# Feed-forward units laid out by place in block, and the gated tile quantised with two-byte products and a minimum

## The chip, the cores and the metric

The kernel runs on one core of a Trainium2 chip. The metric is the device time of one execution in microseconds; the kernel before took 2683.18 us, the median of three runs (2679.95 to 2685.53).

## What is computed

A transformer block on 2048 tokens (4 x 512) of width 512, with 6404 context rows (4 x 1601). The context is taken as one sequence: every token of all four batches attends to all 6404 rows, with 16 heads of 32.

```python
q, k, v = fq_sym(q), fq_sym(k), fq_sym(v)          # int8 grids with a scale per row or per column
attn = fq_unsigned(softmax(q @ k.T))               # 255 levels per row
x = x + (attn @ v) @ Wp + bp

def mx_quant(x):                                   # blocks of 32 along the contraction axis
    xb = x.reshape(s[:-1] + (s[-1] // 32, 32))
    amax = max(abs(xb), axis=-1)
    scale = exp2(floor(log2(amax)) - 6)
    return clip(round(xb / scale), -128, 127) * scale
def mx_linear(x, W, b):
    return bf16_round(mx_quant(x) @ mx_quant(W).T + b)
h = mx_layernorm(layernorm(x))                     # 512 wide
h = gelu(mx_linear(h, W1, b1))                     # 2048 units
x = x + bf16_round(residual + mx_linear(h, W2, b2))
```

The change bears on the second `mx_linear`: its input, the gated tile of 2048 units per token, is quantised in 64 blocks of 32 units, and so are the rows of W2.

## The kernel before

Three functions follow each other on the core. `prepare` (up to about 530 us) walks over 51 tiles of 128 context rows and 16 tiles of 128 tokens: PE turns a tile, projects it to keys and values, VectorE scales and rounds them, ScalarE and GpSimd split the keys into three bf16 parts, PE turns those, and SP stores them. Beside this run the weights of the feed-forward layers in eight pieces of 128 x 2048: SP loads a piece (`load_piece`), VectorE finds each block's power of two (`powers`), rounds to bytes (`weight_bytes`) and widens to bf16 values (`weight_values`, L642), PE turns them, ScalarE copies them out and SP stores them to `w1_dram` or `w2_dram`. Pieces 0 to 3 are W1, four rows of it on a partition; pieces 4 to 7 are W2, whose 2048 columns lie along the free axis. A piece has one of its steps at every context tile, by `piece_at(t, delay)`. The biases b1, b2 and bp (2048 + 512 + 512) are split into three bf16 parts in four steps at tiles 4, 6, 8 and 10 (`split_bias`, L576 to L584); SP stores them after `b_ready`.

`attention` (to about 2388 us) does scores, exponentials, quantisation and the product with the values, row by row. The change does not touch it.

`finish` works on 16 tiles of 128 tokens in steps of two, with a lead: the projection of a tile comes three steps ahead of its gated part. Each engine runs its own hand-written order, and the engines meet in semaphores only.
- PE, per tile: turns the heads (L1201), projects (L1210, L1214), turns the hidden tile (L1222), four banks of the first product (`up`, L1231 and L1234), turns the gated tile (`down`, L1245, which waits for `gq_ready`) and makes the output product (L1248, L1252), which waits for ScalarE's copy of the turned tile.
- ScalarE: copies of the turned heads (L1281), hidden tile (L1296), gated tile (L1316) and output (L1323), the banks of `up` (L1304), gelu (L1308), the residual (L1288) and square roots (L1327).
- VectorE: `quantise_gated`, `quantise_hidden`, the sum of output and residual (L1395), the sum with the projection and its moments (L1403 to L1414), and for every second tile the statistics (`small`, L1428 to L1433), which stand inside `quantise_gated` behind the reduction and wait for a root from ScalarE.
- GpSimd: the last sum (L1189). SP: loads and stores.

`quantise` is used for the hidden and the gated tile alike: the largest magnitude of each block (L1355), maximum with a floor (L1358), the exponent's bits (L1359), the inverse power (L1360), a fused product to int8 (L1361) and a fused product back to bf16 (L1364). The gated tile is `g`, two buffers of 128 x 2048 bf16; unit number o = 32 b + k is place k of block b, and the 32 members of a block lie side by side. VectorE's instructions that depend on one another are separated by a wait on `steps_sem` (`Steps.then_wait`).

## Time and profile before

| | us |
|---|---|
| median of three runs | 2683.18 (2679.95 to 2685.53) |
| span of the profiled execution | 2674.4 |
| VectorE busy in it | 2475.5 |
| PE busy | 2214.1 |
| ScalarE busy | 2010.5 |
| GpSimd busy | 1427.8 |

Times in the rows are in microseconds from the start of the span unless marked ns; DVE is VectorE, ACT ScalarE, POOL GpSimd, PE the matmul engine. In a timeline row stand start, duration, engine, line, operation, output and inputs, shape and count, and in brackets the idle time of that engine just ahead with what ended it; a row without brackets followed without a marked idle time. In a row of a group stand the busy time in all, the mean of one in ns, and the idle time ahead of the group.

### The profile page before, as it was taken

The numbers are of one execution on the slowest core, as the hardware profiler recorded it, in microseconds if no ns is written. First come the engines' busy times: TensorE is split into PE (matmuls) and PEld (weight loads), VectorE is DVE, ScalarE is ACT, GpSimd is POOL, SyncE is SP. The second block draws the span as 40 slices with busy tenths as digits, with TensorE's granted clock in tenths as the row PEclk, the third lists the DMA queues.
The fourth block names the chain that finished last, engine by engine and source line by source line (L and its number), as shares of the span: only waits on it lengthen the run. The fifth ranks groups of instructions, "written<-read, shape, count | busy, mean of one in ns | idle before, by whom it ended". The sixth has DMA issues, their size and how long they took to land. (4 is left out here: it accounts for less than half of the span.)

```text
span 2674.4 us, 53048 instructions
## 1 busy us (share of the span) xinstructions
PE 2214.1 (83%) x20036; PEld 1184.3 (44%) x20036; DVE 2475.5 (93%) x3614; ACT 2010.5 (75%) x1862; POOL 1427.8 (53%) x1863
## 2 busy tenths in 40 slices
PE   8899999788887887778887788877877888878886
PEld 4454455334444444444444444444444444444443
DVE  6998757699999999999999999999999999958997
ACT  4455444378888888888888888888888888865654
POOL 2432223145667676676766667676676766540001
PEclk9999999967778888887878877788778777779999
DMA  7566554599999999999999999999999999990000
GB/s 229 144 158 139 109 119 106 131 193 178 198 184 200 208 175 208 198 191 190 204 203 176 207 202 188 190 198 202 182 202 196 187 201 174 188 216 30 16 21 24
DMA packets 1406581, 445.80 MB, mean 167 GB/s; under 512 B 1337444, under 2 KB 1377892, under 8 KB 1405224
## 3 DMA queue, kind: packets, MB, share of 16 engines
q1 hardware_dynamic: 1391288, 402.62, 80.6%
q10 hardware_dynamic: 15120, 41.05, 5.7%
q8 instruction: 87, 1.43, 0.2%
q14 instruction: 86, 0.70, 0.1%
HBM read 80.70 MB, written 44.12 MB: 47 GB/s over the span
## 5 line engine op out<-in xcount | busy, mean ns | idle before, releaser
L914 DVE TENSOR_SCALAR_CACHE_REDUCE arena<-a_ps_s 128x1281 f32<-128x1281 f32 (+1 forms) x1280 | 1823.7, 1487 | 14.3 <-PE a_ps_s L854 7.7
L961 ACT ACTIVATE arena<-arena,a_bias,a_row_scale 128x3328 uint8<-128x3328 f32 (+1 forms) x512 | 1560.5, 3049 | 231.3 <-POOL a_bias L1026 231.1
L854 PE MATMUL a_ps_s<-arena,q_rep 96*128 96x512 bf16 (+2 forms) x3840 | 1201.8, 434 | 346.2 <-DVE arena L914 317.0
L854 PEld LDWEIGHTS a_ps_s<-arena,q_rep 96*128 (+1 forms) x3840 | 310.3, 108 | 780.1 <-DVE arena L914 451.4
L867 PEld LDWEIGHTS a_ps_o<-v_head,a_nT 128*128 128x128 f16 x13056 | 525.9, 102 | 255.1 <-issue 140.8
L867 PE MATMUL a_ps_o<-v_head,a_nT 128*128 128x32 f16 x13056 | 514.6, 182 | 19.5 <-POOL a_nT L1034 18.2
L1033 POOL CAST a_nT<-arena 128x1664 int16<-128x1664 uint8 x256 | 402.2, 1571 | 201.9 <-DMA arena<-arena 200.3
L1034 POOL CAST a_nT<-arena 128x1664 int16<-128x1664 uint8 x256 | 403.6, 1577 | 0.0
L1022 POOL TENSOR_SCALAR a_row_max<-a_row_max,a_part_max 128x1 f32<-128x1 f32 x256 | 92.5, 361 | 347.3 <-DVE arena L914 340.6
L376 POOL TENSOR_TENSOR p_rest<-p_kq,p_parts 128x512 f32<-128x512 f32 (+1 forms) x51 | 75.2, 1475 | 287.7 <-ACT p_parts L486 287.7
L406 PE MATMUL p_ps_k<-p_wkv,p_ctxT 128*128 128x512 f32 (+1 forms) x408 | 186.1, 599 | 0.0
L406 PE MATMUL p_ps_v<-p_wkv,p_ctxT 128*128 128x512 f32 (+1 forms) x408 | 183.4, 592 | 0.0
L486 ACT ACTIVATE p_parts<-p_kq 128x512 bf16<-128x512 f32 (+1 forms) x51 | 32.1, 630 | 175.4 <-DVE p_kq L600 90.1
L1189 POOL TENSOR_TENSOR f_o<-arena,f_y 128x512 f32<-128x512 f32 x16 | 18.5, 1155 | 264.2 <-DVE f_y L1395 264.2
L406 PEld LDWEIGHTS p_ps_v<-p_wkv,p_ctxT 128*128 128x128 f32 (+1 forms) x408 | 76.7, 188 | 98.4 <-issue 98.4
L406 PEld LDWEIGHTS p_ps_k<-p_wkv,p_ctxT 128*128 128x128 f32 (+1 forms) x408 | 73.8, 191 | 75.5 <-issue 75.5
L914 DVE DVE_READ_ACCUMULATOR arena<-a_ps_s 128x1 f32 x1280 | 105.5, 82 | 0.0
L1018 POOL TENSOR_SCALAR a_row_max<-a_part_max 128x1 f32<-128x1 f32 x256 | 94.9, 371 | 15.0 <-DVE arena L914 14.2
L379 POOL TENSOR_TENSOR p_parts<-p_rest,p_parts 128x512 bf16<-128x512 f32 (+1 forms) x51 | 82.0, 1607 | 37.7 <-ACT p_parts L491 37.7
L1064 POOL TENSOR_SCALAR v_head<-a_late_v 128x256 f16<-128x256 f32 x84 | 96.6, 1150 | 7.1
L590 DVE TENSOR_TENSOR p_kf<-p_ps_k,p_bkv 128x512 f32<-128x512 f32 (+1 forms) x51 | 35.2, 689 | 67.5 <-PE p_ps_k L406 66.9
L961 ACT ACTIVATION_READ_ACCUMULATOR arena<-arena,a_bias,a_row_scale 128x1 f32 x512 | 95.6, 187 | 0.0
(151 smaller groups left out, 1923.0 us busy)
## 6 DMA issues: line engine op xcount, KB each, us to landing
k_parts_transposed<-arena SPq DMA_DIRECT2D x25, 768.0 KB, 6.6
values<-arena SPq DMA_DIRECT2D x51, 256.0 KB, 6.6
p_ctx<-in_ctx_dram SPq DMA_DIRECT2D x25, 512.0 KB, 5.0
arena<-k_parts_transposed ACTq DMA_DIRECT2D x42, 240.1 KB, 4.3
arena<-in_L_ffn_W_dram SPq DMA_DIRECT2D x8, 1024.0 KB, 8.0
arena<-k_parts_transposed ACTq DMA_DIRECT2D x42, 160.1 KB, 3.6
a_late_v<-values ACTq DMA_DIRECT2D x21, 288.0 KB, 4.3
a_late_v<-values ACTq DMA_DIRECT2D x21, 256.0 KB, 4.3
```

What stands on the lines that cost most here:

```text
L376: nc.gpsimd.tensor_tensor(rest1[0:r, :], kq[0:r, :], parts[0:r, 0, :], ALU.subtract).then_inc(rest_ready, 1)
L379: nc.gpsimd.tensor_tensor(parts[0:r, 2, :], rest1[0:r, :], parts[0:r, 1, :], ALU.subtract).then_inc(lo_ready, 1)
L406: last = nc.tensor.matmul(out, ctxT[:, i % 2, j, 0:r], weights[:, j], start=(j == 0), stop=(j == CC - 1))
L854: last = nc.tensor.matmul(ps_s[:, b, n0:n0 + w], q, k_parts[0:3 * HD, slot, start[c] + n0:start[c] + n0 + w], start=True, stop=True)
L867: last = nc.tensor.matmul(ps_o[:, u, 0:HD], nT[:, u, j, :], v_head[:, v_slot, j, :], start=(j == 0), stop=(j == KT - 1))
L914: nc.vector.tensor_scalar(s_row[:, u, start[c]:start[c] + size[c]], ps_s[:, (u + c) % 2, 0:size[c]], 1.0, None, ALU.mult, ALU.max, accum_o ...
L961: nc.scalar.activation(out, s_row[:, u, keys_of_half[half]], ACT.Exp, scale=row_scale[:, u, 0:1], bias=bias[:, u:u + 1], accum_out=zsum[:, ...
L1018: nc.gpsimd.tensor_scalar(m, part_max[:, u, 0:1], part_max[:, u, 1:2], part_max[:, u, 2:3], ALU.max, ALU.max).then_inc(three_done, 1)
L1022: nc.gpsimd.tensor_scalar(m, m, part_max[:, u, 3:4], part_max[:, u, 4:5], ALU.max, ALU.max).then_inc(row_max_ready, 1)
L1033: nc.gpsimd.tensor_copy(low_T[u], bytes_T[:, u, :, 0])
L1034: nc.gpsimd.tensor_copy(high_T[u], bytes_T[:, u, :, 1]).then_inc(unpacked, 1)
L1064: nc.gpsimd.tensor_scalar(v_head[:, h % 2, tiles, :], some, ROUND, ROUND, ALU.add, ALU.subtract).then_inc(v_rounded, 1)
```

## The change

Unit o = 32 b + k moves to position 64 k + b, so that the places lie outside and the 64 blocks inside. For that, `load_piece` fetches W1's rows in another order, with two DMAs of 64 partitions each for a piece; `split_bias` writes b1 reordered, with the rest of the bias copied by instructions of its own; `weight_values` writes W2's pieces (4 to 7) reordered. In `finish`, `quantise_gated` no longer calls `quantise`: the reduction reads a block's members 64 elements apart; its result and the two factors are bf16 tiles of 128 x 64, made by four operations on 16-bit integers or bf16; the tile is multiplied by `up_by` into int16, bounded by 127 and turned to bf16 in place, and multiplied by `down_by` into `gq`. The factors are repeated over the 32 places and contiguous over the 64 blocks. The hidden tile's quantisation stays as it was.

```diff
@@ -107,6 +107,8 @@
     PIECE = 2048
     PIECES = 2 * F * C // P // PIECE
     B = PIECE // MX
+    BLOCKS = F // MX
+    assert 2 * BLOCKS == P and PIECE == F
     HALF_Q = QT // 2
 
 
@@ -255,9 +257,11 @@
                 if n >= 2:
                     sp.wait_ge(w_bytes, n - 1)
                 if n < PIECES // 2:
-                    rows_of = A.w1[n * (PIECE // C) * P:(n + 1) * (PIECE // C) * P, :]
-                    sp.dma_start(w[n % 2].rearrange("p (i c) -> p i c", c=C),
-                                 rows_of.rearrange("(i p) c -> p i c", p=P)).then_inc(w_loaded[n % 2], 16)
+                    units = A.w1.rearrange("(b k) c -> b k c", k=MX)
+                    for half in range(2):
+                        lo = 2 * n * (PIECE // C) + half
+                        sp.dma_start(w[n % 2][half * BLOCKS:(half + 1) * BLOCKS].rearrange("p (i c) -> p i c", c=C),
+                                     units[:, lo:lo + 2 * (PIECE // C) - 1:2, :]).then_inc(w_loaded[n % 2], 16)
                 else:
                     i = n - PIECES // 2
                     sp.dma_start(w[n % 2], A.w2[i * P:(i + 1) * P, :]).then_inc(w_loaded[n % 2], 16)
@@ -321,7 +325,7 @@
                 if g == 2:
                     load_x(0)
                 if g == BIAS_STEP // 2 + 4:
-                    sp.wait_ge(b_ready, 1)
+                    sp.wait_ge(b_ready, 2)
                     sp.dma_start(bias_dram, b_parts).then_inc(b_stored, 16)
                 if g >= 1:
                     store_keys(g - 1)
@@ -569,19 +573,29 @@
         def _(dve):
             steps = Steps(dve, steps_sem)
 
+            def by_unit(part):
+                return part[:, 0:F].rearrange("p (k b) -> p b k", b=BLOCKS)
+
+            def by_block(part):
+                return part[:, 0:F].rearrange("p (b k) -> p b k", k=MX)
+
             def split_bias(step):
 
                 if step == 0:
                     dve.wait_ge(bias_loaded, 48)
                     steps.then_wait(nc.vector.tensor_copy(mid, bias))
                 if step == 1:
-                    nc.vector.tensor_copy(b_parts[0:1, :], mid[0:1, :])
+                    nc.vector.tensor_copy(by_unit(b_parts[0:1]), by_block(mid[0:1]))
+                    nc.vector.tensor_copy(b_parts[0:1, F:], mid[0:1, F:])
                     steps.then_wait(nc.vector.tensor_tensor(bias, bias, mid, ALU.subtract))
                 if step == 2:
                     steps.then_wait(nc.vector.tensor_copy(mid, bias))
-                    nc.vector.tensor_copy(b_parts[32:33, :], mid[32:33, :])
+                    nc.vector.tensor_copy(by_unit(b_parts[32:33]), by_block(mid[32:33]))
+                    nc.vector.tensor_copy(b_parts[32:33, F:], mid[32:33, F:])
                 if step == 3:
-                    nc.vector.tensor_tensor(b_parts[64:65, :], bias[64:65, :], mid[64:65, :],
+                    nc.vector.tensor_tensor(by_unit(b_parts[64:65]), by_block(bias[64:65]), by_block(mid[64:65]),
+                                            ALU.subtract).then_inc(b_ready, 1)
+                    nc.vector.tensor_tensor(b_parts[64:65, F:], bias[64:65, F:], mid[64:65, F:],
                                             ALU.subtract).then_inc(b_ready, 1)
 
             def split(t):
@@ -623,7 +637,7 @@
             blocks = lambda ap: ap.rearrange("p (b k) -> p b k", k=MX)
 
             def powers(n):
-                dve.wait_ge(w_loaded[n % 2], n // 2 * 16 + 16)
+                dve.wait_ge(w_loaded[n % 2], sum(32 if m < PIECES // 2 else 16 for m in range(n % 2, n + 1, 2)))
                 steps.then_wait(nc.vector.tensor_reduce(power[:], blocks(w[n % 2]), AX.X, ALU.max,
                                                         apply_absolute_value=True))
                 steps.then_wait(nc.vector.tensor_tensor(power[:], power[:], floor[:], ALU.max))
@@ -639,7 +653,8 @@
             def weight_values(n):
                 dve.wait_ge(w_bytes, n + 1)
                 after_first(dve, w_turned, 2 * n)
-                nc.vector.scalar_tensor_tensor(blocks(wi), blocks(wq8), 1.0 / 64.0, over(power[:], MX),
+                out = blocks(wi) if n < PIECES // 2 else wi.rearrange("p (k b) -> p b k", b=BLOCKS)
+                nc.vector.scalar_tensor_tensor(out, blocks(wq8), 1.0 / 64.0, over(power[:], MX),
                                                ALU.mult, ALU.mult).then_inc(wi_ready, 1)
                 dve.wait_ge(wi_ready, n + 1)
 
@@ -1120,11 +1135,13 @@
         h8 = ph.sb("h8", [P, C], I8)
         hq = ph.sb("hq", [P, 2, C], BF16)
         hT = ph.sb("hT", [P, 2, CC, P], BF16)
-        floor, exponent = ph.sb("floor", [P, BF]), ph.sb("exponent", [P, BF], I32)
-        power, inverse = ph.sb("power", [P, BF]), ph.sb("inverse", [P, BF])
+        floor, exponent = ph.sb("floor", [P, BC]), ph.sb("exponent", [P, BC], I32)
+        power, inverse = ph.sb("power", [P, BC]), ph.sb("inverse", [P, BC])
+        floor_b, exponent_b = ph.sb("floor_b", [P, BF], BF16), ph.sb("exponent_b", [P, BF], I16)
+        most, down_by, up_by = (ph.sb(n, [P, BF], BF16) for n in ("most", "down_by", "up_by"))
         ones = ph.sb("ones", [BIAS_ROWS, P], BF16)
         g = ph.sb("g", [P, 2, F], BF16)
-        g8 = ph.sb("g8", [P, F], I8)
+        g16 = ph.sb("g16", [P, F], I16)
         gq = ph.sb("gq", [P, 2, F], BF16)
         yc = ph.sb("yc", [P, 2, C], BF16)
         y = ph.sb("y", [P, 2, C], BF16)
@@ -1209,7 +1226,7 @@
                 for j in range(CC):
                     nc.tensor.matmul(ps_p[:], aT[:, k % 2, j, :], wp[:, j, :], start=(j == 0), stop=False)
                 if k == 0:
-                    pe.wait_ge(set_up, 6)
+                    pe.wait_ge(set_up, 8)
                     pe.wait_ge(parts_loaded, 16)
                 nc.tensor.matmul(ps_p[:], ones[:], parts[:, F + C:F + 2 * C], start=False, stop=True).then_inc(p_ready, 1)
 
@@ -1370,8 +1387,25 @@
                         meanwhile()
                     return
                 dve.wait_ge(g_ready, t + 1)
-                quantise(g[:, t % 2, :], g8[:], gq[:, t % 2, :], BF,
-                         lambda: after_first(dve, gT_ready, 2 * (t - 1)), meanwhile).then_inc(gq_ready, 1)
+                units = lambda ap: ap.rearrange("p (k b) -> p k b", b=BF)
+                across = lambda ap: ap.unsqueeze(1).to_broadcast([P, MX, BF])
+                steps.then_wait(nc.vector.tensor_reduce(most[:], g[:, t % 2, :].rearrange("p (k b) -> p b k", b=BF), AX.X,
+                                                        ALU.max, apply_absolute_value=True))
+                if meanwhile:
+                    meanwhile()
+                steps.then_wait(nc.vector.tensor_tensor(most[:], most[:], floor_b[:], ALU.max))
+                steps.then_wait(nc.vector.tensor_tensor(most[:].bitcast(I16), most[:].bitcast(I16), exponent_b[:],
+                                                        ALU.bitwise_and))
+                steps.then_wait(nc.vector.tensor_scalar(up_by[:].bitcast(I16), most[:].bitcast(I16), -1.0,
+                                                        float(0x7F80 + (5 << 7)), ALU.mult, ALU.add))
+                nc.vector.tensor_scalar(down_by[:].bitcast(I16), most[:].bitcast(I16), 1.0, float(-(6 << 7)),
+                                        ALU.mult, ALU.add).then_inc(steps_sem, 1)
+                steps.value += 1
+                steps.then_wait(nc.vector.tensor_tensor(units(g16[:]), units(g[:, t % 2, :]), across(up_by[:]), ALU.mult))
+                steps.then_wait(nc.vector.tensor_scalar(g16[:].bitcast(BF16), g16[:], 127.0, None, ALU.min))
+                after_first(dve, gT_ready, 2 * (t - 1))
+                nc.vector.tensor_tensor(units(gq[:, t % 2, :]), units(g16[:].bitcast(BF16)), across(down_by[:]),
+                                        ALU.mult).then_inc(gq_ready, 1)
                 dve.wait_ge(gq_ready, t + 1)
 
             def quantise_hidden(k):
@@ -1439,7 +1473,9 @@
             nc.vector.memset(floor[:], MX_FLOOR).then_inc(set_up, 1)
             nc.vector.memset(exponent[:], 0x7F800000).then_inc(set_up, 1)
             nc.vector.memset(ones[:], 1.0).then_inc(set_up, 1)
-            dve.wait_ge(set_up, 6)
+            nc.vector.memset(floor_b[:], MX_FLOOR).then_inc(set_up, 1)
+            nc.vector.memset(exponent_b[:], 0x7F80).then_inc(set_up, 1)
+            dve.wait_ge(set_up, 8)
             for n in STEPS:
                 x_tiles, r_tiles, h_tiles, g_tiles = (tiles_of(n + lead) for lead in (LEAD, 2, 1, 0))
                 for s in range(2):
```

## Rows read from the trace of the kernel before

**Rows 1.** The page's first part: busy time, share and instructions of each engine.

```profile
PE 2214.1 (83%) x20036; PEld 1184.3 (44%) x20036; DVE 2475.5 (93%) x3614; ACT 2010.5 (75%) x1862; POOL 1427.8 (53%) x1863
```

**Rows 2.** Stretches: window, length, busy us (instructions) of PE, PEld, DVE, ACT, POOL, clock, DMA, GB/s.

```profile
100.00:200.00 100.00, 94.95 (x401) 49.50 (x399) 94.42 (x133) 52.98 (x76) 37.90 (x24) 0.98 0.61 153
200.00:300.00 100.00, 93.15 (x411) 48.18 (x410) 83.07 (x129) 49.75 (x75) 29.76 (x19) 1.00 0.53 121
2520.00:2540.00 20.00, 17.19 (x100) 8.75 (x99) 18.97 (x36) 14.21 (x18) 1.16 (x1) 1.00 0.03 13
```

**Rows 3.** Timeline of VectorE, last stage: the reductions of gated tiles 6 and 8.

```profile
2526.45 2.28 DVE L1355 TENSOR_REDUCE f_power<-f_g 128x64 f32<-128x2048 bf16 x1
...
2557.29 2.28 DVE L1355 TENSOR_REDUCE f_power<-f_g 128x64 f32<-128x2048 bf16 x1
```

**Rows 4.** Timeline of PE, last stage: output products of tiles 0 and 8, one `up`.

```profile
2444.81 3.63 PE L1252 MATMUL f_ps_y<-arena 128*128 128x512 bf16 x16 [0.45 <-ACT arena L1316]
...
2557.75 0.39 PE L1231 MATMUL f_ps_u<-arena,f_ones 96*128 96x512 bf16 x1 [0.95 <-ACT f_hT L1296]
...
2568.97 3.63 PE L1252 MATMUL f_ps_y<-arena 128*128 128x512 bf16 x16 [1.51 <-ACT arena L1316]
```

**Rows 5.** Timeline of PE at the end: gated tiles 10 and 15.

```profile
2597.00 1.89 PE L1245 MATMUL f_ps_g<-ident,f_gq 128*128 128x128 bf16 x16 [4.13 <-DVE f_gq L1364]
...
2599.20 5.43 PE L1252 MATMUL f_ps_y<-arena 128*128 128x512 bf16 x16
...
2662.12 1.89 PE L1245 MATMUL f_ps_g<-ident,f_gq 128*128 128x128 bf16 x16 [3.21 <-DVE f_gq L1364]
```

**Rows 6.** Timeline of ScalarE at the end: copies of the turned tiles 10 and 12.

```profile
2598.12 1.94 ACT L1316 ACTIVATE arena<-f_ps_g 128x1024 bf16<-128x1024 bf16 x2
...
2627.93 1.94 ACT L1316 ACTIVATE arena<-f_ps_g 128x1024 bf16<-128x1024 bf16 x2 [0.90 <-PE f_ps_g L1245]
```

**Rows 7.** Timeline of VectorE at tile 12: the statistics behind the reduction.

```profile
2620.26 0.18 DVE L1428 RECIPROCAL f_rec<-f_root 128x4 f32<-128x4 f32 x1 [1.78 <-ACT f_root L1327]
```

**Rows 8.** Groups by line and shape, VectorE, 2380 us to the end.

```profile
L1361 DVE SCALAR_TENSOR_TENSOR f_g<-f_g,f_inverse 128x2048 int8<-128x2048 bf16 x16 | 36.7, 2293 | 0.5
...
L1355 DVE TENSOR_REDUCE f_power<-f_g 128x64 f32<-128x2048 bf16 x16 | 36.3, 2268 | 2.2 <-ACT f_g L1308 2.2
...
L1395 DVE TENSOR_TENSOR f_y<-f_yc,arena 128x512 bf16<-128x512 bf16 x16 | 6.8, 425 | 8.3 <-ACT f_yc L1323 7.8
...
L1359 DVE TENSOR_TENSOR f_power<-f_power,f_exponent 128x64 int32<-128x64 int32 x16 | 3.6, 225 | 0.5
```

**Rows 9.** Timeline of VectorE, first stage: the idle times, the bias split.

```profile
56.87 0.69 DVE L590 TENSOR_TENSOR p_kf<-p_ps_k,p_bkv 128x512 f32<-128x512 f32 x1 [1.90 <-PE p_ps_k L406]
...
72.17 1.90 DVE L578 COPY arena<-arena 1x3072 bf16<-1x3072 bf16 x1
...
110.52 4.20 DVE L584 TENSOR_TENSOR arena<-arena 1x3072 bf16<-1x3072 f32 x1
...
131.60 0.69 DVE L590 TENSOR_TENSOR p_kf<-p_ps_k,p_bkv 128x512 f32<-128x512 f32 x1 [1.58 <-PE p_ps_k L406]
```

**Rows 10.** Timeline of PE, first stage: its waits for the keys' parts.

```profile
78.51 0.83 PE L436 MATMUL p_ps_t<-ident,p_parts 128*128 128x128 bf16 x12 [1.90 <-POOL p_parts L379]
...
124.69 1.36 PE L436 MATMUL p_ps_t<-ident,p_parts 128*128 128x128 bf16 x12 [4.89 <-POOL p_parts L379]
```

**Rows 11.** Groups by line and shape, VectorE, to 560 us.

```profile
L642 DVE SCALAR_TENSOR_TENSOR arena<-arena,p_power 128x2048 bf16<-128x2048 int8 x8 | 26.0, 3245 | 0.0
...
L741 DVE TENSOR_SCALAR scales<-scales 128x256 f32<-128x256 f32 x1 | 0.3, 296 | 0.0
```

**Rows 12.** Timeline of ScalarE, first stage: L517 before and after tile 26.

```profile
156.48 1.32 ACT L517 ACTIVATE arena<-p_ps_t 128x1024 bf16<-128x1024 bf16 x1
...
302.65 1.02 ACT L517 ACTIVATE arena<-p_ps_t 128x1024 bf16<-128x1024 bf16 x1
```

**Rows 13.** The page's groups: GpSimd's last sum.

```profile
L1189 POOL TENSOR_TENSOR f_o<-arena,f_y 128x512 f32<-128x512 f32 x16 | 18.5, 1155 | 264.2 <-DVE f_y L1395 264.2
```

## The prediction, made before the result was known

> **What bounds the kernel now.** I read the page's busy shares first [rows 1]: VectorE is busy 2475.5 us of 2674.4 and PE 2214.1. Such a share is a mean over three stages, and the change touches the first (up to about 530 us) and the last (from about 2388 us) and nothing in attention between them. So the next view was the table of stretches [rows 2]. In the last stage VectorE is busy 18.97 of 20 us and PE 17.19 of 20, so both look full. In the first, VectorE is busy 94.42 us of 100 at 100 to 200 us, and 83.07 in the next 100.
>
> Which of two full engines sets the pace is told by the timelines. VectorE starts the reduction of gated tile 6 at 2526.45 and that of tile 8 at 2557.29 [rows 3]: 30.84 us for two tiles, with no idle time marked in between. PE starts the output product (L1252) of tile 0 at 2444.81 and of tile 8 at 2568.97 [rows 4]: 124.16 us for eight tiles, 31.04 for two. What PE waits for there is ScalarE: 1.51 us for the copy of the turned tile (L1316), 0.95 us for the copy of the hidden tile (L1296). That loop, PE to ScalarE to PE, has no VectorE instruction in it, and it is 0.2 us per two tiles longer than VectorE's own work. So **in the steady part a shorter VectorE buys nothing**, and a VectorE over 0.1 us per tile longer takes over at once. That asymmetry governs all that follows.
>
> At the end, once there are no more projections, PE does wait for VectorE: 4.13 and 3.21 us ahead of the turning of tiles 10 and 15 [rows 5] (tile 12 has a like one), and after the first wait its product takes 5.43 us where 3.63 is usual.
>
> **The change in the last stage, per gated tile.** Removed are one reduction (2268 ns), three small operations (225 each) and two fused ones (2293 each) [rows 8]: 7.53 us. For the price of the new ones, the rate is (2293-225)/(2048-64) = 1.04 ns an element, and the fixed part 225-64x1.04 = 158 ns. The one all-two-byte two-operand row, 512 elements in 425 ns, has (425-158)/512 = 0.52 ns an element, twice that rate [rows 8].
> - Two products, all two-byte, inner run of 64 contiguous: 158+2048x0.52 = 1.22 us each. Their int16 result has no row; if it loses the double rate they cost 2.29 each.
> - The minimum, one operand. A one-operand row of four-byte elements, 296 ns for 256, has 0.54 ns an element [rows 11]. Two-byte elements are half as wide: 0.69 us at best, 1.22 if the width brings nothing. I take 0.69, because one operand at four bytes already has the double rate. The Trainium skill (VectorE: DVE Perf Modes, the perf-mode tier table) gives 693 ns for such an operation of 2048 elements, and the sum would be the same by it.
> - Four small operations of 64 elements: at most 225 each, 0.90; at least 158 each, 0.63. I take 0.90.
> - The reduction, 2048 elements, now read **128 bytes apart**, since the 32 members of a block lie 64 elements from each other. This is the disputed term.
>
> Without the reduction that is 4.03 us, so old and new are equal at a reduction of 3.50 us.
>
> The price of a hop of 128 bytes is in no row. The floor is 2.27 us, as now. It isn't below that, because a reduction of two-byte elements shows one element per 1.04 ns. For the ceiling I take the slowest elementwise rate of the stage, GpSimd's 1155 ns for 512 [rows 13], 2.26 ns an element: 4.62 us. Between them lie two rows. VectorE's operation on elements eight bytes apart is the 296 ns row, at full rate [rows 11]. ScalarE's copy L517 takes 1.32 us while it writes two-byte elements four bytes apart, and 1.02 us later on where it writes them side by side [rows 12]: a hop can cost, there 0.29 ns an element. Here the hop is 16 and 32 times as long as in those rows, so I put the value nearer to the ceiling, at 0.70 ns an element extra: **3.70 us**, which makes the tile 3.70+4.03-7.53 = 0.20 us longer. The Trainium skill (Vector Engine (DVE) Microarchitecture Reference, 5.2 Measured stream behaviour on trn2) speaks against the change: a port keeps its full rate only where its elements come in runs of at least two adjacent four-byte words, and a source that hops at every element took 1.73 ns a column; as an estimate 2048 of those are 3.5 us, and the sum by it would lie within 0.2 us per tile of mine. The 296 ns row, with four-byte words eight bytes apart, does not show that cost.
>
> What 0.20 us more does: VectorE, with 0.1 us to spare per tile, sets the pace. The 11 reductions up to tile 10's gated bytes, for which PE already waits, bring 11x0.20 = 2.2 us. At tile 12 VectorE idles 1.78 us for a root from ScalarE after its reduction [rows 7]; the longer reduction (+1.43) hides there, and what follows is 1.2 us shorter, of which ScalarE can use the 0.90 us for which it waits [rows 6]. Tiles 13 and 14 follow ScalarE's gelu. The last tile adds its 0.20. Together **+1.5 us**.
>
> **The change in the first stage.** VectorE is without idle time until 131.60 us [rows 9] from 57 us on, and PE waits through GpSimd for its keys twice there: 1.90 and 4.89 us [rows 10]. What VectorE gets more of before 124 us, PE gets as delay, and PE is the bound afterwards. The bias split lies in that stretch: two copies of 3072 elements on one partition (the first 1.90 us; the second is like it) and a subtraction, 4.20 us [rows 9]. Each becomes two instructions, the first of which writes 2048 elements 128 bytes apart. At the same 0.70 ns: 3x(1.43+0.16) = **+4.8 us**. With a free hop it is three times the fixed 0.16, and up to 1.6 us if the copies lose their packed rate; at the ceiling, 3x(2.35+0.16) = 7.5.
>
> The second half of the weights (four of the eight pieces) is written with the same hop, L642, now 3245 ns [rows 11]: 4x1.43 = 5.7 us. VectorE has 17 us of 100 idle in the first stretch where they come [rows 2], so I count a third, **+2 us** (0 to 4).
>
> Edits at no cost: the first weights are fetched by two DMAs of 64 partitions instead of one of 128. SP issues four DMAs more, and the next context loads queue behind them, but these run three pairs of tiles ahead and a piece some tiles ahead of its use. The bias's store waits for two increments instead of one; behind it on SP's queue stand only stores and later loads. Two more memsets come while PE's first projection of the last stage is still ahead, and PE's wait for eight increments instead of six stands behind that projection. Turning, products and output work on permuted units in the same number of instructions.
>
> **Sum.** 1.5+4.8+2 = +8.3 us on the profiled execution, whose span is 2674.4; the median of the runs, 2683.18, is 8.8 above that span, and I add the difference to the median: **2691.5 us**, for this case alone 2687 to 2698.
>
> **Rivals.**
> - *The hop is free.* For it: the 296 ns row. The tile is 1.23 us shorter. The steady part gives nothing. Tile 0 comes up to 0.3 us earlier, since ScalarE is then late itself. At tile 10 ScalarE starts its copy at 2598.12 [rows 6], 1.1 us after PE began to turn, with no idle time marked, so it was busy until then and the output product doesn't start earlier. Tile 12 gives ScalarE's 0.90, the last tile 1.23: 2.4 us in all, less 0.5 to 1.6 for the bias: 2681.8. Should PE keep its speed because its waits are shorter, the product of 5.43 us goes back to 3.63 and the turnings of 1.89 us are shorter: 2677.
> - *The hop costs about the ceiling* (slower, one mechanism). The tile is 4.62+4.03-7.53 = 1.12 us longer. It decides from a reduction of 3.6 us on, where VectorE's two tiles exceed 31.04. Then 11x1.12 = 12.3 at tile 10, less 0.6 at tile 12 (the idle 1.78 hides most of the 2.35), plus 1.1: 12.8; bias 7.5, weights 4: +24, 2707. Against it: no row of VectorE is that slow.
> - *The products don't get the double rate.* With int16 as their result, 2x1.07 = 2.1 us a tile back; with a free hop the tile is 0.9 longer: some +10, 2694.
>
> **How the numbers follow.** Forecast 0.38, free hop 0.28, ceiling 0.29, products 0.05. A difference of 0.2% (5.4 us) is about what a measurement can tell from none. Faster by more than that is the free hop with PE's speed kept: 0.13. Within it lie the rest of the free hop, 0.15, and the low end of the forecast, 0.12. Slower is the rest, 0.60. The range for 8 of 10 goes from the free hop's end to just over the ceiling: 2677 to 2709; for the likeliest sign alone, 2687 to 2709.
>
> **What would show it.** The reduction L1355 on the gated tile: 2.27, 3.7 or 4.6 us. The products at 1.22 and the minimum at 0.69. The strided bias copies and L642 longer by the same rate, and PE's wait near 124 us longer than 4.89 by the sum of the bias. The start of PE's output product at tile 8 minus tile 0: 124.2 if the reduction is under 3.6, more above. Waits ahead of tiles 10 and 15 shorter if the hop is free. The prediction is wrong if the reduction is 2.3 us and the time still falls by more than 6 us: then the steady part was VectorE's after all.

## The result, and the profile after

The changed kernel takes **2726.18 us** (median of 4 runs, 2723.17 to 2729.84) where the kernel before, run beside it, takes 2681.56: a ratio of **1.0177**, 95% interval 1.0156 to 1.0197, 45 us more. The forecast had the sign and a fifth of the size, and the time lies 17 us above the range.

I split the profiled span at two marks: PE's first score of attention, and VectorE's memset of `f_mv`, which opens the last stage.

| us | first stage, up to PE's first score | attention | last stage | span |
|---|---|---|---|---|
| before | 533.45 | 1856.39 | 284.56 | 2674.4 |
| after | 577.97 | 1859.75 | 283.48 | 2721.2 |
| difference | +44.52 | +3.36 | -1.08 | +46.8 |

Nearly all of it is in the first stage, for which I had +6.8. In the last stage, where the quantisation was rewritten, it is 1.1 us shorter.

Groups by line and shape of the changed kernel, VectorE, last stage (these answer to [rows 8]; here and below, three dots stand for lines left out):

```profile
L1392 DVE TENSOR_REDUCE f_most<-f_g 128x64 bf16<-128x2048 bf16 x16 | 58.4, 3650 | 3.7 <-ACT f_g L1325 3.7
L1407 DVE TENSOR_TENSOR f_gq<-f_g,f_down_by 128x2048 bf16<-128x2048 bf16 x16 | 19.6, 1225 | 0.5
L1404 DVE TENSOR_TENSOR f_g<-f_g,f_up_by 128x2048 int16<-128x2048 bf16 x16 | 19.5, 1218 | 0.0
L1405 DVE TENSOR_SCALAR f_g<-f_g 128x2048 bf16<-128x2048 int16 x16 | 11.1, 694 | 0.5
...
L1397 DVE TENSOR_TENSOR f_most<-f_most,f_exponent_b 128x64 int16<-128x64 int16 x16 | 3.1, 192 | 0.5
L1401 DVE TENSOR_SCALAR f_down_by<-f_most 128x64 int16<-128x64 int16 x16 | 2.9, 181 | 0.6
```

Reduction 3.65, products 1.22 and 1.23, minimum 0.69, the four small ones 0.74 together: 7.53 us a tile, which is the 7.53 of before. What the two-byte products save, the hopping reduction takes.

Groups of the same kernel up to 560 us: the eight pieces of the weights are one group, so its 6747 ns is a mean of four at 3.25 us and four at 10.24.

```profile
L657 DVE SCALAR_TENSOR_TENSOR arena<-arena,p_power 128x2048 bf16<-128x2048 int8 x8 | 54.0, 6747 | 0.0
...
L596 DVE TENSOR_TENSOR arena<-arena 1x2048 bf16<-1x2048 f32 x1 | 10.2, 10194 | 0.0
L588 DVE COPY arena<-arena 1x2048 bf16<-1x2048 bf16 x1 | 5.7, 5718 | 0.0
L593 DVE COPY arena<-arena 1x2048 bf16<-1x2048 bf16 x1 | 5.6, 5610 | 0.0
```

Timeline of its VectorE (start, length): the parts of the bias, then the second half of the weights. A write or a read "hops" where consecutive elements lie apart, here 128 bytes.

```profile
77.11 1.57 DVE L589 COPY arena<-arena 1x1024 bf16<-1x1024 bf16 x1
...
102.42 0.66 DVE L594 COPY arena<-arena 1x1024 bf16<-1x1024 bf16 x1
...
128.97 1.45 DVE L598 TENSOR_TENSOR arena<-arena 1x1024 bf16<-1x1024 f32 x1
...
203.39 10.27 DVE L657 SCALAR_TENSOR_TENSOR arena<-arena,p_power 128x2048 bf16<-128x2048 int8 x1
...
249.54 10.24 DVE L657 SCALAR_TENSOR_TENSOR arena<-arena,p_power 128x2048 bf16<-128x2048 int8 x1
```

The bias's two copies and last subtraction take VectorE 5.72+1.57+5.61+0.66+10.19+1.45 = 25.20 us, where before they took 1.90+1.79+4.20 = 7.89: **+17.3**, not +4.8. (Each second instruction starts some 0.4 us before the first has ended, so the queue grows by about 16.1.) The weights' four pieces take 4x(10.24-3.25) = **+28.0**, not 5.7. Together 45.3, or 44.1 without the overlap, and 44.5 arrive at the first score.

Timeline of GpSimd over the first of those pieces, and of PE behind it and at the end of the stage (in brackets what the engine waited for):

```profile
202.89 1.59 POOL L380 TENSOR_TENSOR p_rest<-p_kq,p_parts 128x512 f32<-128x512 f32 x1 [4.17 <-ACT p_parts L490]
205.23 8.94 POOL L383 TENSOR_TENSOR p_parts<-p_rest,p_parts 128x512 bf16<-128x512 f32 x1 [0.74 <-ACT p_parts L495]
```

```profile
140.39 1.44 PE L440 MATMUL p_ps_t<-ident,p_parts 128*128 128x128 bf16 x12 [9.87 <-POOL p_parts L383]
214.31 1.44 PE L440 MATMUL p_ps_t<-ident,p_parts 128*128 128x128 bf16 x12 [6.16 <-POOL p_parts L383]
215.54 1.06 PE L451 MATMUL p_ps_w<-ident,arena 128*128 128x128 bf16 x8
...
217.25 4.75 PE L410 MATMUL p_ps_k<-p_wkv,p_ctxT 128*128 128x512 f32 x8
...
225.26 0.83 PE L440 MATMUL p_ps_t<-ident,p_parts 128*128 128x128 bf16 x12
225.93 0.61 PE L451 MATMUL p_ps_w<-ident,arena 128*128 128x128 bf16 x8
...
226.83 3.60 PE L410 MATMUL p_ps_k<-p_wkv,p_ctxT 128*128 128x512 f32 x8
...
577.97 2.30 PE L869 MATMUL a_ps_s<-arena,q_rep 96*128 96x512 bf16 x6 [3.58 <-PEq L57]
```

The wait that was 4.89 us before [rows 10] is 9.87 at 140.39. At 214.31 stands a wait that before did not have: GpSimd's sum of the key's parts (L383), which takes 1.16 to 2.43 us elsewhere in that stretch, takes 8.94 and ends at 214.17, half a microsecond after VectorE's hopping piece. It does so at all four pieces (waits of 4.72 to 6.16 us), and PE's busy time between 200 and 400 us falls from 189.9 to 170.1 of 200. Before, then after (columns as in [rows 2]):

```profile
200.00:400.00 200.00, 189.94 (x799) 96.78 (x798) 144.76 (x237) 94.89 (x148) 57.66 (x39) 1.00 0.53 121
```

```profile
200.00:400.00 200.00, 170.12 (x705) 89.44 (x704) 162.41 (x215) 83.16 (x128) 77.89 (x32) 0.96 0.49 106
```

Behind each such wait there is a second cost. After the 6.16 us PE's turnings take 1.44 and 1.06 us and its product 4.75, where the same ones some 10 us later take 0.83, 0.61 and 3.60; the granted clock has a mean of 0.66 from 214.3 to 222.0 us, between PE's upper level (2.4 GHz, here 1.0) and its lower (1.2 GHz, 0.5), and is 1.00 in the 10 us behind. Up to the first score PE's waits for the keys' parts grow from 17.7 to 49.9 us, its other waits shrink by 1.3, and its busy time grows from 490.99 to 504.66 for the same matmuls, at a mean granted clock of 0.96 for 0.99: 32.2-1.3+13.7 = 44.6. So nearly a third of the delay is PE running slower, and VectorE's surplus doesn't reach PE microsecond for microsecond as a wait, though the totals are alike.

### The profile page after: what moved, and what is told of

The parts are those of the page before. It is cut to its first block and busy times, and to the rows that moved or that the text cites. A ratio compares the mean times of both kernels' runs of the same rounds, so it can differ in the third digit from the quotient of the medians.

```text
span 2721.2 us, 53089 instructions
## 1 busy us (share of the span) xinstructions
PE 2236.1 (82%) x20036; PEld 1194.6 (44%) x20036; DVE 2518.3 (93%) x3651; ACT 2009.3 (74%) x1862; POOL 1452.5 (53%) x1863
## 5 line engine op out<-in xcount | busy, mean ns | idle before, releaser
L383 POOL TENSOR_TENSOR p_parts<-p_rest,p_parts 128x512 bf16<-128x512 f32 (+1 forms) x51 | 108.3, 2124 | 37.7 <-ACT p_parts L495 37.7
```

What stands on the lines that cost most here:

```text
L383: nc.gpsimd.tensor_tensor(parts[0:r, 2, :], rest1[0:r, :], parts[0:r, 1, :], ALU.subtract).then_inc(lo_ready, 1)
```

## The experiments

**1. Which part costs what.** Three kernels put the old order of units back: in the weights' second half, in the bias, in both. Each leaves out a reordering on which the rest of the kernel counts, so its results are wrong; its other instructions are those of the changed kernel.

```diff
-                out = blocks(wi) if n < PIECES // 2 else wi.rearrange("p (k b) -> p b k", b=BLOCKS)
+                out = blocks(wi)                                         # w2_plain, both_plain
-                return part[:, 0:F].rearrange("p (k b) -> p b k", b=BLOCKS)
+                return part[:, 0:F].rearrange("p (b k) -> p b k", k=MX)  # bias_plain, both_plain
```

> W2's values are written side by side, in the old order of units; the reordering of W2 is left out. Theory W (two-byte elements written 128 bytes apart cost about 4.9 ns each on VectorE, and VectorE's surplus ahead of the keys becomes PE's delay): the four widened pieces fall from 10.24 us to 3.25, the first stage shortens by 4 x 7.0 = 28 us, the time is about 2699 us. Theory D (the two half loads of W1 and their queue delay the first stage): nothing changes, 2726. Theory H (most of the W2 writes is hidden, as the prediction counted): 2715 or more.

> b1's parts are written side by side, in the old order of units; the reordering of the bias is left out. Theory W: the two copies of 2048 elements fall from 5.7 and 5.6 us to under 2, the subtraction from 10.2 to about 3, the first stage shortens by about 16 to 17 us, the time is about 2709. Theory D: 2726. If the bias alone were the cause: 2682.

> Neither W2 nor b1 is reordered; W1's loads and the last stage are those of the changed kernel. Theory W: the first stage is as long as before (PE's first score at 533 to 535 us), the last stage as in the changed kernel (about 283.5 us against 284.6), the time within 3 us of before, 2681. Theory D: the first stage stays some us longer by the loads, 2690 or more. Theory L (the last stage has lost by the longer reduction): last stage over 287 us.

| | us | ratio to before, 95% | first score |
|---|---|---|---|
| w2_plain | 2697.69 | 1.0073 (1.0048 to 1.0098) | 550.52 |
| bias_plain | 2710.01 | 1.0108 (1.0078 to 1.0138) | 559.75 |
| both_plain | 2681.74 | 1.0007 (0.9988 to 1.0027) | 533.26 |

Theory W's times (2699, 2709, 2681) came out, and none of D, H and L. The bias alone brings 550.52-533.45 = 17.1 us of VectorE's 17.3, the weights alone 559.75-533.45 = 26.3 of 28.0. Kernels that keep the old order in both reach the first score between 530.65 and 533.45, so each difference holds to about 3 us. With both plain the time is that of before within 0.3%, so the loads in two halves, the two more increments and the whole new quantisation cost nothing that can be measured. The two ways by which the cost reaches PE differ. In bias_plain, timelines of VectorE, GpSimd and PE at the first hopping piece:

```profile
187.68 10.26 DVE L657 SCALAR_TENSOR_TENSOR arena<-arena,p_power 128x2048 bf16<-128x2048 int8 x1
```

```profile
189.51 8.95 POOL L383 TENSOR_TENSOR p_parts<-p_rest,p_parts 128x512 bf16<-128x512 f32 x1 [0.74 <-ACT p_parts L495]
```

```profile
198.61 1.44 PE L440 MATMUL p_ps_t<-ident,p_parts 128*128 128x128 bf16 x12 [6.18 <-POOL p_parts L383]
```

Here the piece holds GpSimd's sum up beside it. From both_plain to bias_plain, which differ in the pieces alone, PE's waits for the keys' parts grow by 17.9 us up to the first score (16.4 to 34.3) and its busy time by 8.8 (493.16 to 502.00). In w2_plain, GpSimd's timeline around the bias's subtraction on VectorE (119.40 to 129.57):

```profile
117.96 2.43 POOL L383 TENSOR_TENSOR p_parts<-p_rest,p_parts 128x512 bf16<-128x512 f32 x1 [0.74 <-ACT p_parts L495]
135.70 1.59 POOL L380 TENSOR_TENSOR p_rest<-p_kq,p_parts 128x512 f32<-128x512 f32 x1 [15.31 <-ACT p_parts L490]
```

GpSimd is not slow there but idle for 15.31 us: the next key stands behind the subtraction in VectorE's own queue.

**2. Is it the hop or the side on which it lies?** The same layout is made with the loops the other way round: the writes lie side by side, the reads hop.

```diff
-                return part[:, 0:F].rearrange("p (k b) -> p b k", b=BLOCKS)
+                return part[:, 0:F].rearrange("p (k b) -> p k b", b=BLOCKS)
...
-                return part[:, 0:F].rearrange("p (b k) -> p b k", k=MX)
+                return part[:, 0:F].rearrange("p (b k) -> p k b", k=MX)
...
-                out = blocks(wi) if n < PIECES // 2 else wi.rearrange("p (k b) -> p b k", b=BLOCKS)
-                nc.vector.scalar_tensor_tensor(out, blocks(wq8), 1.0 / 64.0, over(power[:], MX),
+                if n < PIECES // 2:
+                    out, bytes_in, factor = blocks(wi), blocks(wq8), over(power[:], MX)
+                else:
+                    out = wi.rearrange("p (k b) -> p k b", b=BLOCKS)
+                    bytes_in = wq8.rearrange("p (b k) -> p k b", k=MX)
+                    factor = power[:].unsqueeze(1).to_broadcast([P, MX, BLOCKS])
+                nc.vector.scalar_tensor_tensor(out, bytes_in, 1.0 / 64.0, factor,
```

> The same reordering, but each of the four instructions walks its output side by side and reads 64 bytes (bias, two-byte), 128 bytes (bias, four-byte) or 32 bytes (W2's bytes) apart; the values are the same. Theory W (the price is on the write): reads cost 0.7 ns an element, as in the reduction: W2's pieces 4.7 us (10.24), the copies 3 to 4, the subtraction 5; the time is both_plain plus 4 x 1.4 + 3 x 1.5 = 10 us, about 2691. Theory S (a hop costs the same on either side): 2726, with pieces of 10 us.

2689.49 us, ratio 1.0044 (1.0025 to 1.0063), first score at 544.26. Groups up to 560 us:

```profile
L662 DVE SCALAR_TENSOR_TENSOR arena<-arena,p_power 128x2048 bf16<-128x2048 int8 x8 | 32.0, 3998 | 0.0
...
L596 DVE TENSOR_TENSOR arena<-arena 1x2048 bf16<-1x2048 f32 x1 | 4.5, 4520 | 0.0
L588 DVE COPY arena<-arena 1x2048 bf16<-1x2048 bf16 x1 | 2.9, 2872 | 0.0
```

The eight pieces mean 4.00 us, so the four that hop take 2x4.00-3.25 = 4.75 instead of 10.24. The same elements in the same places cost less than half when the hop is read and not written: of the first stage's 44.5 us, 577.97-544.26 = 33.7 are gone. This is theory W again (2691); S would have left 2726. Width and distance change along with the side here, as bytes are now read 32 bytes apart, where two-byte elements were written 128 apart. The next run keeps them equal.

**3. The price of a hop by itself.** Behind the last output of the kernel before, 24 products and maxima of 128x2048 are added, for six distances, and timed in one execution; the hop is in the output or in one input, the elements have two or four bytes.

```diff
+            for b in (2, 4, 8, 16, 32, 64):
+                hop = lambda ap: ap.rearrange("p (k b) -> p b k", b=b)
+                run = lambda ap: ap.rearrange("p (b k) -> p b k", b=b)
+                a1, a2 = flat[:, 0:F], flat[:, F:2 * F]
+                steps.then_wait(nc.vector.tensor_tensor(hop(into[:, 0:F]), run(a1), run(a2), ALU.mult))
+                steps.then_wait(nc.vector.tensor_tensor(hop(into.bitcast(F32)), run(flat.bitcast(F32)), run(flat.bitcast(F32)), ALU.max))
+                steps.then_wait(nc.vector.tensor_tensor(run(into[:, 0:F]), hop(a1), run(a2), ALU.mult))
+                steps.then_wait(nc.vector.tensor_tensor(run(into.bitcast(F32)), hop(flat.bitcast(F32)), run(flat.bitcast(F32)), ALU.max))
```

> The kernel before, with 24 VectorE operations on 2048 elements of a dead tile behind its last one: for hops of 2, 4, 8, 16, 32 and 64 elements a write of two-byte elements, a write of four-byte elements, a read of two-byte and a read of four-byte elements, the other operands side by side. Its own time is of no interest. Theory P (a two-byte element written alone costs a whole read and write back of its word): two-byte writes cost about 4.9 ns an element at every hop of 4 bytes and up, four-byte writes 1.0 to 1.8 ns at any hop. Theory F (the distance costs): both cost 4.9 ns at 128 bytes and near 1.04 ns at 4 and 8 bytes. Reads under both: 1.04 ns at short hops, 1.7 at 128 bytes.

VectorE's timeline in the added part, in the order two-byte write, four-byte write, two-byte read, four-byte read (L1460 to L1463), for hops of 2 elements, the first and last of 4, the first and third of 8, and of 64:

```profile
2670.65 2.42 DVE L1460 TENSOR_TENSOR f_gq<-f_g 128x2048 bf16<-128x2048 bf16 x1
2673.11 3.09 DVE L1461 TENSOR_TENSOR f_gq<-f_g 128x2048 f32<-128x2048 f32 x1
2676.23 2.29 DVE L1462 TENSOR_TENSOR f_gq<-f_g 128x2048 bf16<-128x2048 bf16 x1
2678.56 2.29 DVE L1463 TENSOR_TENSOR f_gq<-f_g 128x2048 f32<-128x2048 f32 x1
2680.88 4.69 DVE L1460 TENSOR_TENSOR f_gq<-f_g 128x2048 bf16<-128x2048 bf16 x1
...
2691.76 3.79 DVE L1463 TENSOR_TENSOR f_gq<-f_g 128x2048 f32<-128x2048 f32 x1
2695.58 9.22 DVE L1460 TENSOR_TENSOR f_gq<-f_g 128x2048 bf16<-128x2048 bf16 x1
...
2708.72 3.75 DVE L1462 TENSOR_TENSOR f_gq<-f_g 128x2048 bf16<-128x2048 bf16 x1
...
2756.32 9.27 DVE L1460 TENSOR_TENSOR f_gq<-f_g 128x2048 bf16<-128x2048 bf16 x1
2765.62 3.62 DVE L1461 TENSOR_TENSOR f_gq<-f_g 128x2048 f32<-128x2048 f32 x1
2769.28 3.61 DVE L1462 TENSOR_TENSOR f_gq<-f_g 128x2048 bf16<-128x2048 bf16 x1
2772.92 3.63 DVE L1463 TENSOR_TENSOR f_gq<-f_g 128x2048 f32<-128x2048 f32 x1
```

A two-byte read that hops 128 bytes takes 3.61 us, a four-byte write over 256 bytes 3.62: one price, near the reduction's 3.65. A **two-byte write** takes 2.42 at 4 bytes, 4.69 at 8 and 8.72 to 9.27 from 16 on. For two-byte elements the cheapest hop isn't free either: with all operands side by side the product L1404 takes 1.22, and none of these less than 2.29. Neither theory as I put it is right: the cost isn't there at every hop, and it isn't the same for both widths. Side, width and distance all count.

The Trainium skill (SBUF — State Buffer, Specifications (TRN2)) states that full bandwidth wants at least two accesses to each 16-byte line. For the step up from 2.29 the reads agree: two-byte ones are at 2.29 us up to 8 bytes and at 3.75 at 16, four-byte ones at 2.29 at 8 and 3.79 at 16. The writes don't, as both already cost more at 8 bytes (4.69 and 3.09). Why a two-byte write costs so much more than a four-byte one stays open.

**4. Can the rest be hidden by its place?** In read_side 10.8 us remain in the first stage. The bias split moves from tile 4 to tile 32, in read_side and, alone, in the kernel before.

```diff
-    BIAS_STEP = 4
+    BIAS_STEP = 32
```

> As read_side, with the four steps of the bias at context tiles 32 to 38 instead of 4 to 10, where VectorE was busy 62 of 100 us. Theory W with the prediction's reading of the first stage (VectorE without slack before 124 us, PE the bound behind it): PE's waits near 78 and 124 us go, the first stage is about 10 to 14 us shorter than read_side's, 2677. Rival (what is gained early is lost again behind, since the waits there follow from PE): no change, 2689.

> The kernel before with its bias steps at tiles 32 to 38, and nothing else changed: says how much of read_side_late's and tree_late's gain belongs to this move. If the saturated stretch is the reason: 16.4 us of bias work leave it, PE's waits of 1.90 and 4.89 us go, 6 to 8 us less than before, 2673. If not: 2680.

2690.93 us (1.0054, 1.0032 to 1.0075) and 2681.69 (1.0023, 1.0007 to 1.0040): nothing is gained, where 10 to 14 and 6 to 8 us were expected at best. The early waits are gone and others stand at the new place: PE's waits for the keys' parts come to 19.0 us in before_late and 17.7 before, and to 26.2 in read_side_late and in read_side alike. PE's timeline of before_late:

```profile
341.69 1.22 PE L436 MATMUL p_ps_t<-ident,p_parts 128*128 128x128 bf16 x12 [4.63 <-ACT arena L518]
...
365.76 1.38 PE L436 MATMUL p_ps_t<-ident,p_parts 128*128 128x128 bf16 x12 [2.16 <-ACT arena L518]
...
417.86 0.84 PE L436 MATMUL p_ps_t<-ident,p_parts 128*128 128x128 bf16 x12 [2.20 <-ACT arena L518]
```

The bias's copy and subtraction at 333.86 to 338.07, ahead of the first of these waits, hold VectorE for 4.2 us. That VectorE is idle for a share of a stretch does not mean that the next key can wait so long.

**5. Is VectorE's time in the last stage worth anything?** Three kernels change the reduction alone. plain_reduce (both_plain, with the reduction over adjacent elements, which belong to different blocks) shortens it by 1.38 us a tile; tree_late (read_side_late, with the reduction as a sign clear and five maxima of halves) by 1.0, to 2.63; reduce_twice (both_plain) makes it a second time.

```diff
+# plain_reduce: the reduction's input
-                steps.then_wait(nc.vector.tensor_reduce(most[:], g[:, t % 2, :].rearrange("p (k b) -> p b k", b=BF), AX.X,
+                steps.then_wait(nc.vector.tensor_reduce(most[:], g[:, t % 2, :].rearrange("p (b k) -> p b k", k=MX), AX.X,
+# tree_late: in place of the reduction
+                steps.then_wait(nc.vector.tensor_scalar(g16[:], g[:, t % 2, :].bitcast(I16), 0x7FFF, None, ALU.bitwise_and))
+                n = F // 2
+                while n >= BF:
+                    out = most[:] if n == BF else g16[:, 0:n].bitcast(BF16)
+                    steps.then_wait(nc.vector.tensor_tensor(out, g16[:, 0:n].bitcast(BF16),
+                                                            g16[:, n:2 * n].bitcast(BF16), ALU.max))
+                    n //= 2
```

> As both_plain, and the gated tile's reduction reads 32 neighbours, 1.4 us shorter per tile (wrong members). If PE and ScalarE pace the steady part: output products of tiles 0 and 8 still 124.2 us apart, last stage 2 to 6 us shorter (about 280). If VectorE paces it: 16 x 1.4 = 22 us shorter.

> As read_side_late, and the gated tile's reduction replaced by clearing the signs (one operation of 2048 two-byte elements) and five maxima of halves, all side by side: 0.69+0.69+0.43+0.29+0.22+0.19 = 2.5 us instead of 3.65. If PE and ScalarE pace the steady part: 1.0 us at the last tile and as much at tile 12 at most, 2 to 4 us less than read_side_late. If VectorE paces it: 16 x 1.0 = 16 us less.

> As both_plain, with the gated tile's reduction done twice: 3.69 us more per tile. The prediction's asymmetry: VectorE's two tiles become 30.8 - 0.2 + 7.4 = 38 us, past PE's and ScalarE's 31.04, so tiles 0 and 8 lie about 152 us apart instead of 124.2 and the last stage is 11 x 3.69 + 3.69 less what tile 12 hides, some 40 us longer. If the last stage were paced elsewhere throughout: under 10 us longer.

The last stage in pieces, by the output products of tiles 0, 8 and 15:

| us | start to tile 0 | tile 0 to 8 | tile 8 to 15 | to the end | sum |
|---|---|---|---|---|---|
| before | 54.97 | 124.16 | 95.36 | 10.07 | 284.56 |
| after | 56.98 | 124.16 | 93.91 | 8.43 | 283.48 |
| both_plain | 57.34 | 124.15 | 94.00 | 8.42 | 283.91 |
| plain_reduce | 54.47 | 124.16 | 96.54 | 8.47 | 283.64 |
| read_side_late | 56.97 | 124.16 | 93.95 | 8.49 | 283.57 |
| tree_late | 54.61 | 124.16 | 96.09 | 8.40 | 283.26 |

Times: plain_reduce 2680.18 (1.0004, 0.999 to 1.0019), tree_late 2697.04 (1.009, 1.0067 to 1.0113), reduce_twice 2733.51 (1.0201, 1.0183 to 1.0219). Eight tiles take 124.16 us with a reduction of 2.27, 2.63 or 3.65: PE and ScalarE pace them. A reduction of 7.3 brings them to 152.23, where 152 was expected, and the stage is 54.6 longer than both_plain's, not 40: 28.1 there and 26.5 in the other tiles, which pay most of their 3.69 too. So more is paid nearly in full, and less gains nothing, where 2 to 6 us were expected of plain_reduce and 2 to 4 of tree_late. (tree_late's median is 6 us above read_side_late's. Its four runs lie between 2687.99 and 2703.34, and in the profiled one, the lowest, no stage is longer than read_side_late's; where the 6 us come from is open.) By the table, what a shorter reduction saves ahead of tile 0 (57.34 to 54.47) is lost from tile 8 to 15 (94.00 to 96.54), although the wait ahead of tile 10 falls there from 3.79 to 2.20 us. PE's timeline of plain_reduce there:

```profile
2595.98 1.07 PE L1262 MATMUL f_ps_g<-ident,f_gq 128*128 128x128 bf16 x16 [2.20 <-DVE f_gq L1407]
...
2600.01 5.62 PE L1269 MATMUL f_ps_y<-arena 128*128 128x512 bf16 x16 [2.74 <-ACT arena L1333]
...
2628.98 6.48 PE L1269 MATMUL f_ps_y<-arena 128*128 128x512 bf16 x16 [1.34 <-ACT arena L1333]
...
2644.69 5.32 PE L1269 MATMUL f_ps_y<-arena 128*128 128x512 bf16 x16 [2.43 <-ACT arena L1333]
```

Three products of 5.3 to 6.5 us where both_plain has 4.07, 5.56 and 5.31: the six of tiles 10 to 15 take 28.3 us against 25.8. The stretch from tile 8 to 15, in both_plain and then in plain_reduce (columns as in [rows 2]):

```profile
2577.18:2671.18 94.00, 71.90 (x384) 34.51 (x385) 85.14 (x134) 52.73 (x66) 9.24 (x8) 0.93 0.05 20
```

```profile
2569.89:2666.43 96.54, 72.25 (x384) 33.61 (x385) 74.31 (x132) 52.61 (x66) 9.22 (x8) 0.91 0.05 20
```

VectorE has 10.8 us less to do, and the mean granted clock is 0.91 instead of 0.93 (0.89 in tree_late). PE waits 2.9 us less for VectorE (9.1 to 6.2), but 5.3 more for ScalarE's copies of the turned tiles (8.1 to 13.4); the turnings take 1.7 less, the output products 2.5 more, and PE's busy time is 0.35 longer in all. Why PE's slow spells fall on other products is not settled; that the waits for ScalarE and the slow products take back what was freed is what the rows show.

## Why the prediction missed, point by point

- **The last stage** had its prices nearly right: reduction 3.65 us for my 3.70, products 1.22 and 1.23 for 1.22, minimum 0.69 for 0.69. The 3.70 was a choice between bounds 2.35 us apart, so that it lies within 0.05 is luck in good part. The four small operations were 0.74 for 0.90, so the tile was 0.00 longer instead of 0.20, and the stage -1.1 instead of +1.5. Nor did the changes fall where I had put them: by the table of pieces, 2.0 us more ahead of tile 0, which I did not have, stand against 1.5 less from tile 8 to 15 and 1.6 less behind it: the product that follows the last wait of [rows 5] took 5.29 us and takes 3.63 now. The rule of the Trainium skill that I weighed (Vector Engine (DVE) Microarchitecture Reference, 5.2 Measured stream behaviour on trn2; 1.73 ns a column for a hopping source) agrees for the long hop: (3650-158)/2048 = 1.71 ns. For a short one it doesn't: the probe's four-byte reads 8 bytes apart, single words, ran at (2.29-0.158)/2048 us = 1.04 ns.
- **The steady part** is PE's and ScalarE's: 124.15 to 124.17 us in every kernel but reduce_twice.
- **The failed step** is in the first stage: "At the same 0.70 ns". I took one price for a hop, chosen for a read between two bounds (for a write I had one row, ScalarE's, 4 bytes apart), and put it on two-byte writes. Two-byte writes 128 bytes apart cost (10.24-3.25)/2048 = 3.4 ns an element extra on the weights, five times as much. The two copies and the subtraction of the bias, each with its second instruction, cost 5.39, 4.48 and 7.44 us more, for my 1.59 each: +17.3 for +4.8. My ceiling, 2.26 ns in all, was a rate of GpSimd over adjacent elements and bounded nothing. The same section of the Trainium skill gives 1.71 ns for a hopping destination of four-byte words. The four-byte write of the probe agrees, (3.62-0.158)/2048 = 1.69; the two-byte one does not, (9.27-0.158)/2048 = 4.45.
- **"so I count a third"** failed too. The idle 17 us of 100 were real, but the pieces stand ahead of a key in VectorE's queue, and beside GpSimd's sum, which ends behind them after 8.94 us: 26.3 of 28.0 us showed, some two thirds of it as PE's waits and one third as slower matmuls behind them, a term that I did not have. The bias's share was put at all of VectorE's surplus, and 17.1 of 17.3 showed, but not by the one wait that was to be its sign: from 4.89 to 9.87 that grew by 4.98 only. Earlier waits (2.32, 2.60 and 3.76 us, for 1.90 and 0.16) and slower matmuls make up the rest.
- **The rivals.** A free hop is out: the reduction takes 3.65 us in the changed kernel. The ceiling had the mechanism that decides (a hop dearer than taken) on the wrong instruction: it was to act through the reduction in the last stage, and acted through writes in the first. The products have the double rate with int16 results.
- **Edits at no cost**: both_plain has all of them and the new quantisation, at 1.0007 (0.9988 to 1.0027).

The two stages that the change touches come to 44.5-1.1 = +43.4 us; the span grew by 46.8, of which 3.4 lie in attention, whose length moves between 1856.25 and 1862.43 over these kernels, though no edit touches it.

## What to carry to other kernels

Where a layout of two-byte elements has to be permuted on VectorE, let the reads hop and the writes lie side by side: the same permutation cost 4.75 us one way round and 10.24 the other. With four-byte elements the probe shows no such difference at 256 bytes (3.63 and 3.62). Price the two directions separately before the change, and price them on the instructions that prepare the layout once as carefully as on those that profit from it. Idle share of an engine in a stretch hides nothing by itself: look for who stands behind the lengthened instruction in its queue, which engine works beside it, and whether the one that waits runs slower afterwards.

## What the runs showed of the hardware that was not expected

- VectorE, two inputs, 2048 elements a partition: two-byte writes 2.42 us at 4 bytes, 4.69 at 8, 9.22 at 16, 9.27 at 128; four-byte writes 3.09 at 8 and 3.62 at 256; two-byte reads 2.29 up to 8 bytes and 3.61 at 128, against 1.22 with all two-byte operands side by side; four-byte reads 2.29 at 8 bytes and 3.63 at 256.
- GpSimd's sum of 128x512 (L383), started 1.84 us into a piece of the weights (L657, L662), ends 0.5 to 1.0 us behind it, however long the piece: 2.42 us beside the piece of 3.24 in both_plain, 3.90 beside 4.76 in read_side, 8.94 beside 10.27, and 1.16 alone. The Trainium skill (SBUF — State Buffer, SBUF: two separate sides) states that a VectorE operation with two inputs in SBUF and a GpSimd operation that reads SBUF take one pair of ports in turns, each for its whole length. These rows agree in part: no sum ends before its piece, but behind the longest it ends after 0.5 us, less than the 1.16 that it takes alone. As the piece grew by 7.0 us, the sum grew by 6.5.
- PE, after the wait of 6.16 us, ran at a mean granted clock of 0.66 for 7.7 us. Up to the first score it was busy 13.7 us longer with the same matmuls, at 0.96 for 0.99.
- The slow products of PE at the end of the last stage move from tile to tile when VectorE gets faster, at a mean granted clock of 0.93, 0.91 and 0.89 from tile 8 to 15.
